# Graph network on one core: building the adjacency by fixed windows accumulated in PSUM, instead of adding every chunk to it

**Profile.** One profiled execution on the slowest core, in us unless ns is written; L12 is line 12 of the kernel. 1 busy time (PEld: TensorE's weight loads), 2 busy tenths in 40 slices (PEclk: granted clock), 3 DMA queues, 4 the chain that ended last, 5 costly groups with the idle time before them and its releaser, 6 DMA issues.

```text
span 1692.0 us, 26456 instructions
## 1 busy us (share of the span) xinstructions
PE 1395.8 (82%) x6514; PEld 797.8 (47%) x6514; DVE 1049.9 (62%) x3429; ACT 673.0 (40%) x1263; POOL 67.0 (4%) x60
## 2 busy tenths in 40 slices
PE   1566566566999949899896999999899999969798
PEld 1111111112677737666664555555555555547575
DVE  7677677675333353333345888888688888863423
ACT  6555455456777732010103344335234433531000
POOL 4000000000011120000002000000000000010000
PEclk9999999999999989989897999999999999979899
DMA  1000000001433339000104223232122223290010
GB/s 47 1 0 0 0 0 0 0 0 52 134 125 119 120 114 415 0 1 0 40 0 128 61 62 85 73 84 75 48 61 66 81 73 83 82 379 34 0 55 22
DMA packets 106733, 115.10 MB, mean 68 GB/s; under 512 B 10503, under 2 KB 105510, under 8 KB 105766
## 3 DMA queue, kind: packets, MB, share of 16 engines
q1 hardware_dynamic: 106662, 114.31, 20.9%
HBM read 68.45 MB, written 45.84 MB: 68 GB/s over the span
## 4 chain that ended last, share of the span: by engine, by line
PE 71%; DVE 8%; ACT 8%; DVEq 6%; issue 5%; DMA 1%; SPq 0%; POOL 0%; ACTq 0%; POOLq 0%
PE psum L777 24%; PE psum L915 16%; PE psum L925 16%; PE psum L733 6%; DVEq L1118 5%; ACT arena L578 4%; PE psum L818 2%; DVE arena L1100 2%; PE psum L853 2%; PE psum L807 2%; PE psum L795 1%; ACT arena L638 1%; DVE adjacency L1127 1%; PE psum L896 1%; ACT arena L625 1%
## 5 line engine op out<-in xcount | busy, mean ns | idle before, releaser
L777 PE MATMUL psum<-adjacency,arena 128*128 (+1 forms) x3000 | 444.6, 306 | 39.8 <-ACT arena L610 14.3
L777 PEld LDWEIGHTS psum<-adjacency,arena 128*128 128x128 f16 x3000 | 293.7, 100 | 171.5 <-issue 44.8
L733 PE MATMUL psum<-arena 125*128 125x500 f16 x400 | 224.4, 606 | 149.8 <-DVE arena L1100 144.2
L915 PE MATMUL psum<-arena 128*128 (+1 forms) x800 | 319.7, 501 | 1.5 <-ACT arena L684 1.5
L925 PE MATMUL psum<-adjacency,arena 128*128 128x400 f32 x800 | 315.4, 503 | 3.4 <-DVE adjacency L1399 3.4
L578 ACT ACTIVATE arena<-psum 128x1000 f16<-128x1000 f32 x200 | 200.5, 1003 | 157.3 <-PE psum L733 157.3
L1399 DVE CUSTOM_DVE_ANT_0 adjacency<-adjacency 128x400 f32<-128x400 f32 x400 | 225.1, 572 | 17.3 <-ACT adjacency L699 6.8
L1392 DVE CUSTOM_DVE_ANT_0 adjacency<-adjacency,psum 128x400 f32<-128x400 f16 x400 | 225.7, 566 | 7.2 <-PE psum L915 4.5
L699 ACT ACTIVATE adjacency<-adjacency,arena 128x400 f32<-128x400 f32 x400 | 209.5, 614 | 49.3 <-DVE arena L1416 49.3
L925 PEld LDWEIGHTS psum<-adjacency,arena 128*128 128x128 f32 x800 | 152.1, 191 | 123.0 <-issue 6.3
L733 PEld LDWEIGHTS psum<-arena 125*128 125x128 f16 x400 | 45.3, 113 | 328.8 <-issue 130.2
(11 more groups left out here) (154 smaller groups left out, 928.8 us busy)
## 6 DMA issues: line engine op xcount, KB each, us to landing
adjacency<-adjacency_by_dst SPq DMA_DIRECT2D x80, 500.0 KB, 3.6
adjacency_by_src<-adjacency SPq DMA_DIRECT2D x1, 20000.0 KB, 52.0
adjacency_by_dst<-arena SPq DMA_DIRECT2D x150, 128.0 KB, 1.7
adjacency<-adjacency_by_src SPq DMA_DIRECT2D x2, 8000.0 KB, 23.0
x_after_l<-arena SPq DMA_DIRECT2D x10, 320.0 KB, 5.3
arena<-x_after_l SPq DMA_DIRECT2D x10, 320.0 KB, 4.6
arena<-in_x SPq DMA_DIRECT2D x8, 320.0 KB
adjacency<-adjacency_by_src SPq DMA_DIRECT2D x1, 2400.0 KB, 10.5
```

The source lines that it names most:

```text
L733: pe.matmul(psum[:, k % BANKS, 0:KEYS], hot_slo[:, k % HOTS // GROUP, :, k % GROUP], hot_key[:, k % HOTS, :], start=True, stop=True).then_ ...
L777: last = pe.matmul(psum[:, bank, 0:HALF], parts[:, k, tt, :], A[:, tt, ds(c * BW + h * HALF, HALF)], start=start, stop=stop)
L915: pe.matmul(psum[:, j % SBANKS, 0:SW], HT[:, j * P:(j + 1) * P], HT[:, ds(c * SW, SW)], start=True, stop=True).then_inc(s_s, 1)
```

**Starting point.**

- median of 3 runs: 1697.81 us (1694.07 to 1700.16)
- span of the profiled execution: 1692.0 us
- busy, TensorE matmul: 1395.8 us (82%)
- busy, VectorE: 1049.9 us (62%)
- busy, ScalarE: 673.0 us (40%)
- chain that ended last, line L733 (the chunk's product): 6% of the span
- chain that ended last, VectorE's queue at L1118 (register load): 5% of the span

**Reference program.**

```python
dst = jnp.minimum((3125 * uniform(key, (50000,)) ** 2.0).astype(jnp.int32), 99999)
_o = jnp.argsort(dst, stable=True)
dst = dst[_o]
...
# layer 0 (GIN), h = relu(layernorm(x)) as in every layer, and x = x + layer(h)
agg = jax.ops.segment_sum(x[src], dst, num_segments=N_NODES)
h = (1.0 + eps) * x + agg
h = h @ W1 + b1
...
return gelu(h * ln_g + ln_b) @ W2 + b2
...
# layers 1 and 3 (GCN), three and two times
h = h @ W
msg = h[src] * norm[:, None]
agg = jax.ops.segment_sum(msg, dst, num_segments=n)
return agg + b
...
# layer 2 (attention), twice
scores = jnp.sum(x[row] * x[col], axis=-1)
scores = jax.nn.leaky_relu(scores, negative_slope=0.2)
w = jax.nn.softmax(scores, axis=0)
msgs = w[:, None] * x[col]
return jax.ops.segment_sum(msgs, row, num_segments=n_nodes)
```

**Modification.** The windows of 20 destinations are now fixed: 160 of them over 3200 columns. A chunk that touches several windows is taken once for each, so that there are 400 + 160 = 560 steps, each one chunk and one window. Which chunk and which window a step has is computed on the chip: VectorE marks for each chunk the range of its steps, and matmuls with these marks carry keys, source parts and window numbers to the steps. Steps of one window accumulate into the same PSUM bank (window modulo 4), whose address TensorE takes from a register: one 32-bit word for two steps is loaded into it, and its fields are cut out by register operations. Around each step's product TensorE issues two products of one column from a row of zeros, one that closes and one that opens an accumulation group, in the window's bank or, where the window doesn't end, in a spare one. ScalarE copies each finished window once, straight into the adjacency, when TensorE's count of steps reaches a value in a register. No zeroing, no table of counts in SBUF and no addition are left. A general path for edges that aren't sorted stands behind a flag.

The core of the diff:

```diff
-ROUNDS = -(-N // WIN)
-FAR = 10000.0
+NWIN = NPAD // WIN
+STEPS = CHUNKS + NWIN
+SHALF = STEPS // 2
+UNIT = 512
+FLOOR_MULT = 3277
+FLOOR_SHIFT = 16
 TURN = 40
-LOADED = 20
-BANKS = 8
+WBANKS = 4
 HT_AT = TILES - 5
 GROUP = 4
 HOTS = 8
-PREP_TILES = 3
-DVE_ZEROS = 2
-ACT_ZEROS = 11
-
-PREPARED = 14
-WIDE_STEPS = 4
-AHEAD = 4
+PREP_TILES = 11
+
+PREPARED = 27
+WIDE_STEPS = 2
...
-        with act.Fori(0, CHUNKS // TURN) as i:
-            for k in range(0, TURN, 2):
-                b = k % BANKS
-                act.wait_ge(s_out, i * TURN + TURN + k + 2)
-
-                act.wait_ge(s_acc, i * TURN + TURN + k + 2 - BANKS)
-                act.activation(counts[:, b:b + 2, :], psum[:, b:b + 2, 0:KEYS], ACT.Copy).then_inc(s_cnt, 1)
+        act.wait_ge(s_words, 1)
+        with act.Fori(0, NWIN // WBANKS) as i:
+
+            ends = nc.values_load_multi_w_load_instructions(
+                last_step[:, ds(i * WBANKS, WBANKS)], engines=[mybir.EngineType.Activation], min_val=TURN,
+                max_val=TURN + STEPS)[1]
+            for k in range(WBANKS):
+                act.wait_ge(s_out, ends[k])
+                act.activation(A[:, :, ds((i * WBANKS + k) * WIN, WIN)],
+                               psum[:, k, 0:KEYS].rearrange("p (t w) -> p t w", w=WIN), ACT.Copy).then_inc(s_win, 1)
...
     def _(pe):
         pe.wait_ge(s_ident, 4)
+        pe.wait_ge(s_iota16, 6)
+        pe.wait_ge(s_prep, 2)
+        pe.transpose(psum[0:1, 7, 0:GC], drop_row, ident[0:GC, 0:GC]).then_inc(s_sel, 1)
         pe.wait_ge(s_prep, PREPARED)
+        for h in range(2):
+            at_half = slice(h * SHALF, (h + 1) * SHALF)
+            for g in range(GROUPS):
+                pe.matmul(psum[0:EC, h, 0:SHALF], qc16[:, g, 0:EC], selected[:, g, at_half], start=(g == 0), stop=False)
+                pe.matmul(psum[0:EC, h, 0:SHALF], kr16[:, g, :], selected[:, g, at_half], start=False, stop=False)
+            pe.matmul(psum[0:EC, h, 0:SHALF], neg_one16, iota_s[0:1, at_half], start=False, stop=True)
+            for g in range(GROUPS):
+                pe.matmul(psum[0:1, 4 + h, 0:SHALF], neg_chunk16[:, g:g + 1], selected[:, g, at_half],
+                          start=(g == 0), stop=False)
+            pe.matmul(psum[0:1, 4 + h, 0:SHALF], one16[0:1], iota_s[0:1, at_half], start=False, stop=True)
+            for g in range(GROUPS):
+                last = pe.matmul(psum[0:EC, 2 + h, 0:SHALF], slo16[:, g, :], selected[:, g, at_half],
+                                 start=(g == 0), stop=(g == GROUPS - 1))
+            last.then_inc(s_sel, 1)
         for g in range(GROUPS):
-            for b, v in enumerate((key, slo, dst_f, shi)):
-                pe.transpose(psum[0:EC, b, g * GC:(g + 1) * GC], v[:, g, :], ident[0:GC, 0:GC])
-            pe.transpose(psum[0:1, 4, g * GC:(g + 1) * GC], base[:, g:g + 1], ident[0:GC, 0:GC])
-        pe.transpose(psum[0:1, 4, CHUNKS:CHUNKS + GC], span, ident[0:GC, 0:GC]).then_inc(s_keyT, 1)
-
-        pe.wait_ge(s_keysb, 7)
-
+            last = pe.matmul(psum[0:1, 6, 0:NWIN], one16[0:GC], from_win[:, g, :],
+                             start=(g == 0), stop=(g == GROUPS - 1))
+        last.then_inc(s_sel, 1)
+
+        pe.wait_ge(s_words, 1)
         pe.sem_inc(s_out, TURN)
-        with pe.Fori(0, CHUNKS // TURN) as i:
-            for k in range(TURN):
-                pe.wait_ge(s_hk, i * TURN + k + 1)
-                if k % 2 == 0:
-
-                    pe.wait_ge(s_cnt, i * (TURN // 2) + k // 2 + 1)
-                pe.matmul(psum[:, k % BANKS, 0:KEYS], hot_slo[:, k % HOTS // GROUP, :, k % GROUP], hot_key[:, k % HOTS, :],
-                          start=True, stop=True).then_inc(s_out, 1)
-
-        pe.wait_ge(s_keysb, 7)
+        pe.wait_ge(s_flag, 1)
+        pe.wait_ge(s_iota16, 8)
+
+        def open_bank(bank):
+
+            pe.matmul(pflat[:, ds(bank * 512 + KEYS, 1)], blank_row, blank_row[:, 0:1], start=True, stop=False)
+
+        def close_bank(bank):
+
+            return pe.matmul(pflat[:, ds(bank * 512 + KEYS, 1)], blank_row, blank_row[:, 0:1], start=False, stop=True)
+
+        for b in (0, *range(WBANKS, 2 * WBANKS)):
+            open_bank(b)
+        with pe.Fori(0, STEPS // TURN) as i:
+            for k in range(0, TURN, 2):
+
+                word = nc.values_load_multi_w_load_instructions(
+                    step_word[:, ds(i * (TURN // 2) + k // 2, 1)], engines=[mybir.EngineType.PE], min_val=0,
+                    max_val=(NWIN + 1) << 12)[1][0]
+                pe.wait_ge(s_win, (word >> 12) + 1)
+                for h in range(2):
+                    n = k + h
+                    fields = word >> (6 * h) if h else word
+                    pe.wait_ge(s_hk, i * TURN + n + 1)
+                    pe.matmul(pflat[:, ds((fields & (WBANKS - 1)) * 512, KEYS)],
+                              hot_slo[:, n % HOTS // GROUP, :, n % GROUP], hot_key[:, n % HOTS, :],
+                              start=False, stop=False)
+                    close_bank(fields & (2 * WBANKS - 1)).then_inc(s_out, 1)
+                    open_bank((word >> (6 * h + 3)) & (2 * WBANKS - 1))
+        for b in (0, *range(WBANKS, 2 * WBANKS)):
+            last = close_bank(b)
+        last.then_inc(s_out, 1)
...
-        dve.memset(ones, 1.0).then_inc(s_ones, 1)
+        dve.memset(ones, 1.0)
         dve.memset(zero, 0.0).then_inc(s_ones, 1)
-        dve.memset(zeros_of(0, DVE_ZEROS), 0.0).then_inc(s_zero, 1)
-        dve.wait_ge(s_edges, 32)
-
-        link(dve.tensor_copy(dst_f, dst_i))
-        link(dve.tensor_reduce(base, dst_f, AX.X, ALU.min))
-        link(dve.tensor_copy(base_ii, base))
-        link(dve.tensor_scalar(base_ii, base_ii, 0xFFFE, None, ALU.bitwise_and))
-        link(dve.tensor_copy(base, base_ii))
-        link(dve.tensor_tensor(rel, dst_f, base.unsqueeze(2).broadcast_to([GC, GROUPS, EC]), ALU.subtract))
-        link(dve.tensor_reduce(span, rel, AX.XY, ALU.max))
-
-        link(dve.tensor_scalar(part_i, src_i, 7, None, ALU.arith_shift_right))
-        link(dve.tensor_copy(shi, part_i))
-        link(dve.tensor_scalar(dst_i, src_i, P - 1, None, ALU.bitwise_and))
-        link(dve.tensor_copy(slo, dst_i))
-        link(dve.scalar_tensor_tensor(out=key, in0=shi, scalar=float(WIN), in1=rel, op0=ALU.mult, op1=ALU.add))
-
-        link(dve.tensor_scalar(beyond, rel, float(WIN), FAR, ALU.is_ge, ALU.mult))
-        link(dve.tensor_tensor(key, key, beyond, ALU.add))
+        dve.wait_ge(s_edges, 64)
+        link(dve.tensor_tensor(drop, dst_i[:, :, 0:EC], dst_i[:, :, 1:EC + 1], ALU.subtract))
+        link(dve.tensor_reduce(drop_row, drop, AX.XY, ALU.max))
+        link(dve.tensor_scalar(floor_i, dst_i, FLOOR_MULT, None, ALU.mult))
+        link(dve.tensor_scalar(q_i, floor_i, FLOOR_SHIFT, None, ALU.arith_shift_right))
+        dve.wait_ge(s_iota16, 1)
+        link(dve.tensor_tensor(qc16, q_i, chunk.unsqueeze(2).broadcast_to([GC, GROUPS, EC + 1]), ALU.add))
+        link(dve.tensor_copy(first_win, q_i[:, :, 0]))
+        link(dve.memset(first_win[0:1, 0:1], 0.0))
+        link(dve.tensor_tensor(step_lo, first_win, chunk, ALU.add))
+        link(dve.tensor_scalar(step_hi, qc16[:, :, EC], 1.0, None, ALU.add))
+        dve.wait_ge(s_iota16, 3)
+        for g in range(GROUPS):
+            link(dve.tensor_scalar(from_step[:, g, :], iota_s[0:GC], step_lo[:, g:g + 1], None, ALU.is_ge))
+            link(dve.scalar_tensor_tensor(out=selected[:, g, :], in0=iota_s[0:GC], scalar=step_hi[:, g:g + 1],
+                                          in1=from_step[:, g, :], op0=ALU.is_lt, op1=ALU.mult))
+        for g in range(GROUPS):
+            link(dve.tensor_scalar(from_win[:, g, :], iota_s[0:GC, 0:NWIN], first_win[:, g:g + 1], None, ALU.is_ge))
+        link(dve.tensor_scalar(shi_i, src_i, 7, None, ALU.arith_shift_right))
+        link(dve.tensor_scalar(slo_i, src_i, P - 1, None, ALU.bitwise_and))
+        link(dve.tensor_copy(slo16, slo_i))
+        link(dve.tensor_tensor(rel, shi_i, q_i[:, :, 0:EC], ALU.subtract))
+        link(dve.scalar_tensor_tensor(out=key512, in0=rel, scalar=float(WIN), in1=dst_i[:, :, 0:EC], op0=ALU.mult,
+                                      op1=ALU.add))
+        link(dve.tensor_scalar(kr16, key512, 1.0 / UNIT, None, ALU.mult))
...
+        dve.wait_ge(s_sel, 1)
+        link(dve.tensor_reduce(most_drop, psum[0:1, 7, 0:GC], AX.X, ALU.max))
+        dve.tensor_scalar(unsorted, most_drop, 0.0, None, ALU.is_gt).then_inc(s_flag, 1)
+        link(dve.tensor_scalar(sorted_flag, most_drop, 0.0, None, ALU.is_le))
+        link(dve.tensor_scalar(safe, iota_s[0:1, :], float(CHUNKS - 1), 0.0, ALU.subtract, ALU.max))
+        link(dve.memset(win[:, STEPS:], float(NWIN)))
+        for h in range(2):
+            at_half = slice(h * SHALF, (h + 1) * SHALF)
+            dve.wait_ge(s_sel, h + 2)
+            dve.tensor_tensor(off_safe[:, at_half], psum[0:1, 4 + h, 0:SHALF], safe[:, at_half], ALU.subtract)
+            dve.tensor_copy(key_at[:, at_half], psum[0:EC, h, 0:SHALF])
```

(213 more changed lines are left out.)

40 lines of the change are left out of this document (7 added, 33 removed).

**Effect.**

| | before | after |
|---|---|---|
| median of 3 runs | 1697.81 us | 2121.57 us (2115.62 to 2122.71) |
| span of the profiled execution | 1692.0 us | 2119.8 us |

What follows compares the result with a forecast made beforehand. The prediction took TensorE's queue and array, partly overlapping, to bound the adjacency loop at 0.75 us a step: 420 us less the old 358, plus 3 before the loop, about +65 us, so 1760 us, range 1620 to 1840 us.

Steps and rivals of the forecast that it cites:

- VectorE, which set 0.90 us a chunk before, is relieved of addition and register load: Adjacency loop: addition (0.41 us) and load (0.22 us) leave VectorE; about 0.4 us a step remains, 225 us over 560 steps.
- The array needs about 0.7 us a step: TensorE's array in the loop: 0.40 us product, two one-column products at 0.11 us each, 0.1 us gaps.
- The queue needs about 0.72 us a step: TensorE's queue in the loop: 0.24 us load, 0.13 plain and 0.14 fused register operations, 0.21 issue of six instructions.
- Queue and array overlap in part, so 0.75 us a step: Adjacency loop: each load is waited for before the next address is known; 420 us in all, against 358.
- 3 us more before the loop: Before the loop: zeroing goes, but small steps, matmuls and a one-partition chain come; a few us more, summed as 3.
- The strongest way to the other side, a clock that rises in the dense stream: Loop: with full queue-array overlap too, 0.5 us a step, 280 us in all, kernel near 1625 us; faster given 0.34.

**Why the prediction was wrong.**

The main cause: the loop that builds the adjacency went from 365 us to 789 us, because the queue of TensorE's sequencer, which issues its instructions and works out computed addresses, has 22 register entries for every pair of steps, and needs 2.81 us a pair. With banks and windows constant (an even pattern, so that the adjacency isn't the right one) and ScalarE's wait values too, so that only the few entries for waits were left, and every product left in, the kernel took 1709 us instead of 2122. The forecast was 65 us more, with 0.61 on slower; the measured 424 us have that direction, but not that size.

- *VectorE, which set 0.90 us a chunk before, is relieved of addition and register load.* Right, and worth nothing: it then waited 577 us for TensorE.
- *The array needs about 0.7 us a step.* Right: with constant banks the products came every 0.68 us, TensorE 100% busy. The parts fit too: 0.40 was taken for the product, and with the small ones taken out two products came 0.41 us apart, which the queue may set, so it is an upper bound; 0.32 was taken for two small ones and gaps, and the rest of the 0.68 is 0.27.
- *The queue needs about 0.72 us a step.* This is the step that failed, by a factor of two: it needs 1.40 us. The count was short: 7 register operations and half a load a step were assumed, and there are 11 entries, among them a check of the loaded value (151 and 18 ns) that was not priced; by durations that is 0.66 us a step instead of 0.51, though the load itself, taken at 483 ns, lasted only 301. The price was the larger error: an operation was taken at the duration in its row, 32 to 46 ns, though after the start of a 36 ns ALU_OP it takes 97 ns until the next one starts. These unseen 61 ns add 0.67 us over 11 entries. The issue of the products was put at 0.21 us, and the rest left for it is 0.07. 0.72 + 0.15 + 0.67 - 0.14 gives 1.40. The Trainium skill states this in "Perfetto Trace Analysis", section "Per-instruction lifecycle" (its part on the sequencer-only instruction), for an instruction that the sequencer handles alone: only its execution is in the profile, and fetch, decode and wait are not. By that page the row is a lower bound of what an entry costs, and the trace agrees, with 97 ns against 36. The spacing must be read from the starts of entries that follow each other, not from durations.
- *Queue and array overlap in part, so 0.75 us a step.* They overlap well; the longer one sets the pace. With closing and opening products and their addresses taken out, the pair took 1.66 us, the queue's sum alone; with the word loaded but no address computed, the array's 1.36 hid about 1.05 us of queue, and the kernel stayed at 1707 us.
- *The terms of 424 us.* Making the addresses of closing and opening constant takes the loop from 789 to 465 us and leaves the small products in: 324 us, by ten entries a pair. Making the rest constant, ScalarE's loaded wait values included, takes it to 380 us: 85 us more, of which ScalarE's part was not taken out by itself. The last 15 us over the loop before are the array's, 560 steps at 0.68 us.
- *3 us more before the loop.* Right: its first product came at 36.2 us before and comes at 39.6 us, 3.4 us later. Some 1.5 us are won back between the last product and the first one with the adjacency, so that what follows starts 426 us later with a loop that is 424 us longer.
- *The strongest way to the other side, a clock that rises in the dense stream.* As far as durations tell it did not come: the product took 605 ns with TensorE busy 100% of the time too. So even a nearly free queue left the change 1% slower, with the two small products and their 0.27 us a step in place; an accumulation without them was not tried.

The range had its upper end at 1840 us because the estimates of queue and of array both lay near 0.7 us a step, and only the array's stood on a product's row; the queue's had no measured spacing under it.

**What to carry to other kernels.**

Count the entries of the compiled queue in a dynamic loop, not the lines of the source, and price each by the distance between starts (here 97 ns for an operation whose row says 36): computed addresses on a fast engine's queue can cost more than the work that they steer. Two products of one column at constant addresses cost at least 0.27 us of array time a step (0.68 against 0.41), which shows only where the array sets the pace; at computed addresses the two cost 0.58 us of queue a step. Before work is moved off the engine that sets the pace, work out what the next one needs per step, its queue as a line of its own beside its array.

**What the runs showed of the hardware.**

- Sequencer work hides behind the array as long as it is shorter: 0.76 us of load and check a pair changed the kernel from 1709.4 to 1707.1 us. A load of one register lasts 301 ns in TensorE's queue in this loop, of 20 on VectorE, in the kernel before, 4.49 us.
- Two products of 500 columns follow each other after 0.41 us (closing taken out), but a product of one column starts only 0.54 us after one of 500 (constant banks), though the rows of the large ones say 605 ns in both runs. Why, no run here shows.
- The loop's product takes 605 ns for 500 columns with TensorE busy 54% (kernel after), 62% (closing taken out), 86% (closing back at a constant address) and 100% (constant banks) of the time alike, and the profile grants the full clock in all of them. The first products with the adjacency tell of both levels. The source view and the window after the loop:

```profile
L851 PE MATMUL psum<-adjacency,arena x24: 299/474/474, 833.4 to 844.9; 128*128 128x320 f16 x24
...
830.00:850.00 20.00, 13.57 (x93) 8.80 (x93) 4.04 (x5) 16.28 (x40) 0.00 (x0) 0.83 0.40 115
```

320 columns take 474 ns in the median there and 299 ns in the steady stage. 180 columns more are 75 ns at 2.4 GHz and 150 ns at 1.2 GHz, so 500 columns would be 374 ns at the upper level and 624 ns at the lower (an estimate from these rows). The 605 ns fit the lower level, against the granted clock of 1.00 in the window of that stretch. For a single bf16 product with 128 x 128 weights at the lower level the Trainium skill gives ("TensorE: Matmul & The Clock Gate", section "Single matmul latency") 219 cycles and one for each column at 1.2 GHz. That makes an estimate of 599 ns for 500 columns, and the trace agrees with 605; for 320 columns it makes 449 ns, where the trace has 474. That the products ran at the lower level is an inference from these durations. Why a TensorE that is always busy should stay there was not tried, and stays open.
